# An audio tower block on eight cores: five small moves of work between engines, banks and times

**Profile.** One profiled execution on the slowest core, in us unless ns is written; L12 is line 12 of the kernel. 1 busy time (PEld: TensorE's weight loads), 2 busy tenths in 40 slices (PEclk: granted clock), 3 DMA queues, 4 the chain that ended last, 5 costly groups with the idle time before them and its releaser, 6 DMA issues.

```text
span 118.4 us, 2476 instructions; the slowest of 8 cores (114.8 to 118.4 us)
## 1 busy us (share of the span) xinstructions
PE 102.6 (87%) x932; PEld 74.2 (63%) x935; DVE 75.9 (64%) x187; ACT 61.3 (52%) x137; POOL 53.2 (45%) x81
## 2 busy tenths in 40 slices
PE   5993799999899788979699898899699998979880
PEld 1341467687687667759675484553499986757460
DVE  0241976989981865866977946487553368595552
ACT  1533072973958490056978632600374499868400
POOL 8304969999991000250646002699009984000000
PEclk9999679999999999999999999999999999999999
DMA  2879999970500000000000000000007872000002
GB/s 87 158 166 309 253 218 320 427 229 7 116 6 3 3 6 0 0 0 6 0 0 3 0 6 0 0 0 0 0 6 166 221 165 48 0 0 6 0 0 66
DMA packets 4489, 8.88 MB, mean 75 GB/s; under 512 B 973, under 2 KB 2509, under 8 KB 4350
## 3 DMA queue, kind: packets, MB, share of 16 engines
q1 hardware_dynamic: 3486, 7.72, 24.4%
q10 hardware_dynamic: 800, 0.56, 2.2%
q0 software_dynamic: 192, 0.46, 1.6%
HBM read 6.42 MB, written 0.20 MB: 56 GB/s over the span
## 4 chain that ended last, share of the span: by engine, by line
PE 44%; DVE 25%; ACT 11%; DMA 7%; issue 6%; POOL 4%; ACTq 1%; DVEq 0%
DMA wb<-in_wb_dram 7%; PE ps L436 7%; PE ps L721 5%; ACT prob L1257 4%; DVE nmax L892 3%; DVE mix L1078 3%; DVE acc L1031 3%; PE ps L783 3%; PE ps L772 3%; PE ps L426 2%; PE ps L454 2%; PE ps L646 2%; PE ps L518 2%; DVE beats L1150 2%; PE ps L390 2%
## 5 line engine op out<-in xcount | busy, mean ns | idle before, releaser
L1257 ACT ACTIVATE prob<-ps,nmax 128x256 f32<-128x256 f32 x48 | 19.9, 485 | 6.2 <-DVE nmax L892 6.2
L892 DVE TENSOR_REDUCE nmax<-ps 128x2 f32<-128x512 f32 x24 | 15.7, 681 | 8.7 <-PE ps L749 3.5
L390 PE MATMUL ps<-onesb 128*128 128x512 bf16 (+1 forms) x62 | 16.4, 417 | 1.5 <-POOL onesb L1408 1.3
L436 PE MATMUL ps<-tri,prob 128*128 128x128 f32 x96 | 15.1, 282 | 1.5 <-ACT prob L1257 1.4
L436 PEld LDWEIGHTS ps<-tri,prob 128*128 128x128 f32 x96 | 10.5, 141 | 4.1 <-ACT prob L1257 2.8
L390 PEld LDWEIGHTS ps<-onesb 128*128 128x128 bf16 x65 | 6.5, 106 | 8.8 <-issue 3.0
L1475 POOL TENSOR_TENSOR rs<-vv,mhalf 128x2 f32<-128x2 f32 (+1 forms) x5 | 3.2, 647 | 7.4 <-DVE vv L970 7.3
L376 PE MATMUL ps<-xah,wah 128*96 128x512 f32 x8 | 3.8, 480 | 2.7 <-POOL wbl L1422 2.7
L454 PE MATMUL ps<-probT,va 128*32 128x64 f32 x192 | 5.2, 225 | 0.8 <-DVE probT L901 0.4
L426 PE MATMUL ps<-khl,qmhl 32*128 32x256 f32 x72 | 5.6, 292 | 0.0
L783 PE MATMUL ps<-w 128*128 128x192 f32 x24 | 5.3, 330 | 0.0
(11 more groups left out here) (266 smaller groups left out, 283.1 us busy)
## 6 DMA issues: line engine op xcount, KB each, us to landing
w<-in_w_dram SPq DMA_DIRECT2D x1, 1728.0 KB, 16.0
qst<-q3m SPq DMA_DIRECT2D x7, 128.0 KB, 3.3
w<-in_w1a_dram SPq DMA_DIRECT2D x1, 672.0 KB, 12.4
xa<-in_xa_dram SPq DMA_DIRECT2D x2, 256.0 KB, 5.2
rows<-in_rows_dram SPq DMA_DIRECT2D x1, 486.0 KB, 11.6
wina<-in_wina_dram SPq DMA_DIRECT2D x1, 451.0 KB, 7.9
winb<-in_winb_dram SPq DMA_DIRECT2D x2, 225.5 KB, 9.4
w<-in_w1b_dram SPq DMA_DIRECT2D x1, 341.2 KB
```

Of the source, the lines that this page charges most:

```text
L390: nc.tensor.matmul(ps[:, bank, 0:n], onesb[:, 0:128], onesb[:, 0:n], start=True, stop=True)
L436: last = nc.tensor.transpose(ps[:, turn_bank(n), kc * 256 + i * 128:kc * 256 + (i + 1) * 128], prob[:, n % 3, i * 256 + kc * 128:i * 256 + ...
L892: nc.vector.tensor_reduce(nmax[:, n % 4, :], ps[:, score_bank(n), :].rearrange("p (a n) -> p a n", a=2), AX.X, ALU.max, negate=True).then_ ...
L1257: last = nc.scalar.activation(prob[:, n % 3, i * 256:(i + 1) * 256], ps[:, score_bank(n), i * 256:(i + 1) * 256], ACT.Exp, bias=nmax[:, n ...
```

**Timings so far.**

| what | value |
|---|---|
| profiled execution, device time | 120.24 us |
| span of the slowest core (core 4) | 118.4 us |
| spans of the eight cores | 114.8 to 118.4 us |
| TensorE busy | 102.6 us (87%) |
| VectorE, ScalarE, GpSimd busy | 75.9, 61.3, 53.2 us |
| chain that ended last, by engine | PE 44%, DVE 25%, ACT 11%, DMA 7%, issue 6%, POOL 4% |
| TensorE idle ahead of K's first projection, released by GpSimd's `wbl` | 2.65 us, to 12.67 us |
| K's passes of 512 columns behind it | 0.43 us apart to 16.3 us, then 0.23 |
| granted TensorE clock, slices of 2.96 us from 11.84 and 14.80 us | 0.6 and 0.7; 0.9 or more elsewhere |
| convolution taps (VectorE, PSUM and SBUF in) | 0.48 us alone, nine in 3.85 us beside GpSimd's `a1` |
| output products of the state-space block (L620), 36 instructions | from 64.75 us, 2.93 us busy |
| GpSimd's sum of w2's halves (L1519), 3 instructions | 4.1 us, no idle ahead |

**Reference program.**

```python
qkv = (x @ qkv_w.T + qkv_b).reshape(B, L, nw, 3, HEADS, HEAD_DIM)
q = q.reshape(B, HEADS, nw, Q_STRIDE, L // Q_STRIDE, HEAD_DIM).max(axis=3)
attn = softmax(einsum('bhwqd,bhwkd->bhwqk', q, k) * scale);  o = einsum('bhwqk,bhwkd->bhwqd', attn, v)
...
y = ys.transpose(1, 0, 2, 3) + D[None, None, :, None] * xh      # ys: the scan's outputs
g = y * silu(z)
g = g * rsqrt(mean(g * g, -1) + EPS) * rms_w
return g @ W_out + x
...
gate, idx = top_k(swapaxes(softmax(x @ w_router.T), 1, 2), cap)  # per expert, half of the tokens
h = w1 on the chosen tokens;  attention and gelu;  o = w2 on them;  x + both halves of the output
```

**Change tried.** Five moves. (1) The low parts of K's weights are formed on VectorE instead of GpSimd, between the low parts of x's two halves, and TensorE makes the three passes that need no low weight ahead of the wait for them. (2) The last V projection goes to bank 0 and no longer waits for `o_read`; the product with V of the fourth window takes that wait. (3) A diagonal matrix of D (`skip`) multiplies x on TensorE into the output banks, ahead of the output products; GpSimd's, ScalarE's and VectorE's parts of the old way go. (4) GpSimd's sum of w2's halves waits for `yhat`. (5) Two of the last block's three normalisings are cut in three pieces, spread over three turns of VectorE's loop.

```diff
-        VB = (7, 6, 7, 6)
+        VB = (7, 6, 7, 0)
...
+            def k_high_passes(bank, tb, half):
+                c, n, o = slice(C + half * HC, C + (half + 1) * HC), slice(tb * 512, (tb + 1) * 512), ps[0:HC, bank, :]
+                nc.tensor.matmul(o, wah[:, c], xah[:, n], start=True, stop=False)
+                nc.tensor.matmul(o, wah[:, c], xal[:, n], start=False, stop=False)
+                nc.tensor.matmul(o, wbh[:, c], xbhl[:, n], start=False, stop=False)
+            def k_low_passes(bank, tb, half):
...
+                nc.tensor.matmul(o, wal[:, c], xah[:, n], start=False, stop=False)
+                return nc.tensor.matmul(o, wbl[:, c], xbhl[:, n], start=False, stop=True)
...
+                if w == 3 and r == 0:
+                    pe.wait_ge(o_read, 2)
...
+            pe.wait_ge(wk_high, 2)
+            k_high_passes(0, 0, 0)
+            k_high_passes(1, 0, 1)
             pe.wait_ge(wk_low, 2)
-            project_k(0, 0, 0)
-            project_k(1, 0, 1)
+            k_low_passes(0, 0, 0).then_inc(k_done, 1)
+            k_low_passes(1, 0, 1).then_inc(k_done, 1)
...
                 if n in VALUES_AT:
-                    pe.wait_ge(o_read, VALUES_AT[n] - 1)
+                    if VALUES_AT[n] == 2:
+                        pe.wait_ge(o_read, 1)
...
+            def add_skip(c):
+                nc.tensor.matmul(ps[:, YB[c], 0:L], skip[:, c, :], xc[:, c, :], start=True, stop=False)
+            pe.wait_ge(skip_ready, 1)
+            pe.wait_ge(xdt_ready, 1)
+            add_skip(2)
+            pe.wait_ge(dec_ready, 1)
+            add_skip(0)
+            add_skip(1)
             pe.wait_ge(xdt_ready, 2)
             pe.wait_ge(xdt_decayed, 1)
...
-                    give(outputs(hp, i)[0], i, 0, 0, 2 * hp + i, start=True, stop=True)
+                    give(outputs(hp, i)[0], i, 0, 0, 2 * hp + i, start=False, stop=False)
...
-                    give(outputs(hp, i)[1], i, 1, 2, 2 * hp + i, start=True, stop=False)
+                    give(outputs(hp, i)[1], i, 1, 2, 2 * hp + i, start=False, stop=False)
... VectorE
             low_x(0)
+            c = slice(C, 2 * C)
+            dve.wait_ge(wk_high, 1)
+            nc.vector.tensor_tensor(wal[:, c], wa[:, c], wah[:, c].bitcast(F32), ALU.subtract).then_inc(wk_low, 1)
+            dve.wait_ge(wk_high, 2)
+            nc.vector.tensor_tensor(wbl[:, c], wb[:, c], wbh[:, c].bitcast(F32), ALU.subtract).then_inc(wk_low, 1)
             low_x(1)
...
-                nc.vector.tensor_tensor(gt[:, c, :], ps[:, YB[c], 0:L], sz[:, c, :], ALU.mult).then_inc(gt_step, 1)
-            def add_own(c):
-                dve.wait_ge(gt_step, c + 1)
-                dve.wait_ge(own_ready, c + 1)
-                nc.vector.tensor_tensor(gt[:, c, :], gt[:, c, :], acc[:, c, :], ALU.add).then_inc(gt_ready, 1)
+                nc.vector.tensor_tensor(gt[:, c, :], ps[:, YB[c], 0:L], sz[:, c, :], ALU.mult).then_inc(gt_ready, 1)
             for c in range(XC):
                 gate_outputs(c)
-                add_own(c)
...
-                if n in (5, 9):
-                    normalise3(n // 4 - 1)
+                g, step = divmod(n - 5, 4)
+                if step == 0 and g >= 0:
+                    dve.wait_ge(pv_done, U + g + 1)
+                    read_heads(otB[:, g, :], ps[:, OB[g % 2], 0:L])
+                if step == 1 and g >= 0:
+                    divide_heads(W + g, otB[:, g, :], rsum3[:, g, :])
+                if step == 2 and g >= 0:
+                    turn_heads(W + g, oT[:, g, :], otB[:, g, :])
... ScalarE
+            act.wait_ge(tri_in, 16)
+            for c in range(XC):
+                last = nc.scalar.activation(skip[:, c, :], eye, ACT.Copy, scale=col("dd", c))
+            last.then_inc(skip_ready, 1)
...
-            act.wait_ge(gated_x, 1)
-            for c in range(XC):
-                nc.scalar.activation(acc[:, c, :], acc[:, c, :], ACT.Copy, scale=col("dd", c)).then_inc(own_ready, 1)
... GpSimd
-            pool.wait_ge(wk_high, 1)
-            nc.gpsimd.tensor_tensor(wal[:, c], wa[:, c], wah[:, c].bitcast(F32), ALU.subtract).then_inc(wk_low, 1)
-            pool.wait_ge(wk_high, 2)
-            nc.gpsimd.tensor_tensor(wbl[:, c], wb[:, c], wbh[:, c].bitcast(F32), ALU.subtract).then_inc(wk_low, 1)
...
-            pool.wait_ge(conv_step, len(TAPS_ORDER))
-            pool.wait_ge(z_ready, 1)
-            pool.wait_ge(xc_ready, XC)
-            nc.gpsimd.tensor_tensor(acc[:, 0:XC, :], xc[:], sz[:], ALU.mult).then_inc(gated_x, 1)
...
             pool.wait_ge(w2_in, 16)
+            pool.wait_ge(yhat_ready, 1)
             for j in (0, 3, 6):
```

More of the change, by code:

```diff
@@ L127, in audio_tower @@
         aneg = sb("aneg", [128, SH])
+        skip = sb("skip", [128, XC, 128])
         def col(name, i=0, n=1):
@@ L245, in audio_tower @@
         y_done, gt_ready, gsq_ready = sem("y_done"), sem("gt_ready"), sem("gsq_ready")
-        own_ready, gt_step, xdt_decayed = sem("own_ready"), sem("gt_step"), sem("xdt_decayed")
-        gated_x = sem("gated_x")
+        skip_ready, xdt_decayed = sem("skip_ready"), sem("xdt_decayed")
         ms_done, ms_ready, rt_done, h2_ready = sem("ms_done"), sem("ms_ready"), sem("rt_done"), sem("h2_ready")
@@ L909, in unit_copy3, with read_heads, divide_heads @@
                 nc.vector.tensor_copy(turned3(n), ps[:, TR[(U + n) % 2], :]).then_inc(pt_v, 1)
-            def normalise(k, src, ot, rsm, dst):
+            def read_heads(ot, src):
                 nc.vector.transpose(ot, src).then_inc(o_read, 1)
+            def divide_heads(k, ot, rsm):
                 dve.wait_ge(o_read, k + 1)
@@ L920, in normalise, with turn_heads @@
                                         ALU.mult).then_inc(o_step, 1)
+            def turn_heads(k, dst, ot):
                 dve.wait_ge(o_step, 2 * k + 2)
                 nc.vector.transpose(dst, ot).then_inc(ot_ready, 1)
+            def normalise(k, src, ot, rsm, dst):
+                read_heads(ot, src)
+                divide_heads(k, ot, rsm)
+                turn_heads(k, dst, ot)
             def normalise1(w):
@@ L1437, in _ @@
             pool.wait_ge(w_low, 2)
+            pool.wait_ge(wk_low, 2)
             pool.wait_ge(x_low, 4)
```

**Predicted.** Five pieces each act on the chain of their own stretch, so prices add: -0.7 -0.7 +0.3 -0.85 -0.4 = -2.35 us, or 117.9. Other cores gain less at K, so 118.2 us, range 117.1 to 119.6.

**Outcome.** The kernel now needs 1.7% less time.

The changed kernel took 118.75 us (median of 6, 117.99 to 119.61) against 120.25 us (median of 6, 120.13 to 120.55). The ratio is 0.9825, 95% interval [0.9801, 0.9848], which is 118.15 us. The ratio leaves out executions in which one die ran at a lower TensorE clock than the other (four of the changed kernel's six); the medians contain them. The profiled span of the slowest core, core 4 both times, fell from 118.4 to 116.2 us.

What follows compares the result with a forecast made beforehand.

Steps and rivals of the forecast that it cites:

- Normalising in pieces: Last attention: the normalising's four operations delay a maximum by about 0.4 us; in pieces, 0.4 us off.
- w2's sum: At the count on the chain, 1.03 us beside GpSimd's w2 work: moving that behind yhat frees 0.85 us.
- the sum would harm nothing in its new place: Behind yhat: VectorE's later work reads PSUM, and convolution taps of that kind were not slowed beside GpSimd.
- Last V in a score bank: First attention: TensorE stood 0.73 us for the normalising that freed its bank; bank 0 is free, 0.7 us off.
- the copies behind would follow: After the last V projection: exponentials and copies behind it follow the earlier start, giving the whole 0.7 us.
- K's weights: Before the first scores: GpSimd's subtractions hold TensorE idle 2.65 us; with VectorE doing them, only 0.7 us comes off.
- work that does not move: Before the first scores: VectorE's low parts of K end at 18.29 us, after earlier VectorE work taken as fixed.
- expected less on other cores: Before the first scores: cores whose K weights came earlier gain less than 0.7 us.
- The feared loss by the clock: First scores: TensorE, idle 2.6 us before them instead of before K, runs them at the lower clock, +1.2 us.
- D times x on TensorE: State-space block: three products add 1.3 us before the output products, VectorE's additions leave; output projection loses 0.3 us.

**Why the prediction came out close, and where its terms were off.**

The main cause of the measured 2.1 us is two moves late in the kernel: cutting the last attention's normalisings in pieces (1.02 us on every core) and moving GpSimd's sum of w2's halves behind `yhat`, the masked tokens (0.86 us). The kernel before with these two moves alone had a ratio of 0.9838; the changed kernel without the one or the other had 0.9974 and 0.9983, and the stretch that the move had shortened was back at its old length.

- **Normalising in pieces, forecast 0.4 us, measured 1.02.** This was the term that was mis-sized. The 0.4 us is what one gets by giving the maximum that began at 104.61 us to the scores that ended near 104.2 us; those were the next unit's. Its own scores were ready at 103.24, so it stood behind all four operations of the normalising, 1.37 us, and after the cut behind one, 0.33. The mechanism was right and the size was not. All of it comes from the first of the two normalisings that were cut: behind the second no maximum stood.
- **w2's sum, forecast 0.85 us, measured 0.86.** VectorE's count of 128x2 elements, with both inputs in SBUF, took 1027 ns beside GpSimd's addition and 164 ns without it. The forecast that the sum would harm nothing in its new place also held: it now runs beside VectorE's split behind `yhat`, which reads PSUM and stayed at 0.43 us. The Trainium skill, "SBUF — State Buffer", section "Who interferes with whom", states that a VectorE instruction with two SBUF inputs contends with a GpSimd instruction that reads SBUF, and that with at most one SBUF input, outside the two-port modes, there is none; its section "SBUF: two separate sides" states that whichever starts first holds the shared ports for its whole instruction. The trace agrees: the count ended 0.02 us behind GpSimd's third addition in the kernel before (82.84 us on core 4) and with w2's sum moved back (82.35 us on core 6).
- **Last V in a score bank, forecast 0.7 us, measured 0.51.** The step that failed was that the copies behind would follow: TensorE's wait of 0.73 us went and the next product with V came 0.99 us sooner, but the one behind it only 0.51, because TensorE then waited 0.41 us for a copy that VectorE made only after the same normalising.
- **K's weights, forecast 0.7 us, measured 0.5 to 0.75** on a middle core, by the stretch from the arrival of x's second half to the first scores. The size was about right, the mechanism only in part. The prediction read core 4, where TensorE, held by GpSimd's subtractions, came last; it took VectorE's work ahead of K's low parts as work that does not move, and expected less on other cores. That step failed: this work did move. In the three kernels that have K's subtractions on GpSimd the scores waited for VectorE already on 21 of 24 cores, and by the prediction's account these would have gained nothing. From x's second half to the second low part of K VectorE took 7.72 us in the middle of those 24 cores and 7.16 in the middle of the 40 cores with the move. One piece of it, the low part of x's second half, took 0.96 to 0.98 us on each of the 27 cores of all 64 on which a GpSimd subtraction was running when it began, and 0.68 to 0.79 on the 37 others. That is the wait of w2's count once more: both inputs in SBUF, and an end that follows GpSimd's by a fixed time, here 0.54 to 0.55 us. That the forecast size came out on a middle core is luck. On core 4 of the changed kernel against core 4 of the kernel before both gains add to 1.08 us: 0.58 from TensorE, as forecast, and 0.50 from VectorE's shorter work. The time of the slowest core did not show the move: the changed kernel with K's subtractions back on GpSimd had a ratio of 0.9819, and its interval, up to 0.988, has room for 0.66 us. The feared loss by the clock is real on single cores, but it struck 12 of the 24 cores without the move and 16 of the 40 with it.
- **D times x on TensorE, forecast a loss of 0.3 us, measured 0.2 on cores at full clock and up to 0.6 on others.** With D times x back on GpSimd, ScalarE and VectorE the stretch from VectorE's first mix to the mean square took 7.52 to 7.85 us in place of 7.74 to 8.45. The products' own time, 1.46 us, was sized well (1.3); VectorE's three additions were saved as said, and the projection still starts later against the mixes.

The sum came out at 118.15 us by the ratio against 118.2 forecast, and that it came so close is in part luck, as errors cancel: 0.6 us too little for the normalising, 0.2 too much for V, and on the slowest core a loss to the lower clock that the sum did not have. On core 4, the slowest of both profiles, the account is: the end of the first attention's last normalising 1.44 us earlier (x's earlier arrival 0.54, K 1.08, V 0.51, less 0.70 by the lower clock after the scores), 0.16 lost up to the first mix, 0.92 lost from there to the mean square (full clock before, lower clock ahead of the block after), 0.86 gained at the count, 0.06 lost up to the last attention, 1.02 gained at the normalising: 2.18 us.

**What to carry to other kernels.**

Match a late instruction with its own input before pricing its delay: list the producer's instances and the consumer's by number, not by nearness in time. Look on every core for what came last before pricing an idle time: TensorE stood for 2.65 us ahead of K's projection on core 4, and yet on 21 of 24 cores the scores that follow did not wait for TensorE. Look for a short operation that takes many times its neighbours' length beside another engine, in the rows of one line with unequal durations (1027 and 164 ns here), and move the other engine's bulk work to where the first engine reads PSUM. Where a long block of work is not urgent as a whole, cut it so that the urgent one waits for one piece only; where nothing waits behind it, the cut gains nothing.

**What the runs showed of the hardware that had not been expected.**

Behind the state-space block, stretches that no move touched agreed to 0.09 us or better over all cores of all eight kernels, up to the result (8.23 to 8.25 us from the second product with V to it). What differed from core to core was the arrival of the inputs (x's second half between 7.5 and 10.7 us), the way from there to the first scores (7.06 to 8.40 us), and the granted TensorE clock in two places: after the first scores, 18.36 us to the maximum of unit 10 at full clock and up to 21.15 us otherwise, and at the state-space projections, where the window from 52 to 57 us shows 0.66 to 0.70 on four cores of the changed kernel and 1.00 on the other four. After like idle times the clock fell on some cores and not on others: in the changed kernel core 0 had TensorE idle for 1.31 us ahead of the scores and took 19.64 us for that stretch (granted clock 0.72 from 17 to 23 us, a mean of the half and the full clock), core 4 was idle for 1.97 us with the same result (19.59 us, 0.72), and core 7 for 1.46 us and ran at full clock (18.36 us, 1.00). Whoever compares kernels of this kind by the slowest core compares these places first.
